# A new order of the batch loop's work on every engine of an early-fusion attention and expert kernel

**Trace summary.** How to read it: one execution, slowest core, us unless ns; L and a number is a source line. 1 busy time by engine, 2 the same in 40 slices (tenths; PEclk the granted TensorE clock), 3 DMA queues, 4 the chain that set the end, 5 groups by cost and what they waited for, 6 DMA issues and landing times. The chain is left out here.

```text
span 3430.2 us, 81090 instructions
## 1 busy us (share of the span) xinstructions
PE 2760.7 (80%) x21777; PEld 2126.7 (62%) x21777; DVE 2547.3 (74%) x11421; ACT 2484.9 (72%) x11137; POOL 2171.2 (63%) x4328
## 2 busy tenths in 40 slices
PE   4788888888888888888888888888888888756775
PEld 3566666666666666666666666666666666536664
DVE  1788888888888887888888888888878888722221
ACT  2988878888878887887888888878878888611111
POOL 3466766667667676676766766766667666635554
PEclk8799989999889998998998999989989998878887
DMA  2000100000000000000000000000000000017774
GB/s 57 16 18 19 23 17 21 18 23 22 15 22 20 17 22 19 22 19 19 22 16 21 23 19 20 21 19 20 18 22 23 18 15 19 12 48 176 181 178 90
DMA packets 184206, 118.99 MB, mean 35 GB/s; under 512 B 100304, under 2 KB 175244, under 8 KB 183724
## 3 DMA queue, kind: packets, MB, share of 16 engines
q1 hardware_dynamic: 149356, 94.33, 10.0%
q0 software_dynamic: 34368, 19.34, 3.8%
HBM read 66.81 MB, written 33.40 MB: 29 GB/s over the span
## 5 line engine op out<-in xcount | busy, mean ns | idle before, releaser
L843 ACT ACTIVATE JK<-S,thr 128x165 f32<-128x165 f32 x2688 | 1122.7, 430 | 3.3 <-POOL thr L608 1.7
L831 ACT ACTIVATE E<-bank,nb 128x165 f32<-128x165 f32 x1344 | 512.6, 402 | 208.8 <-DVE S L1030 156.5
L665 POOL DMA_INDIRECT slot_token<-TOKI,SLOT x512 | 538.3, 1051 | 191.9 <-issue 186.1
L646 POOL TENSOR_SCALAR X<-S,nt 128x165 f32<-128x165 f32 x1344 | 552.2, 428 | 36.0 <-DVE LIST L1105 18.1
L843 ACT ACTIVATION_READ_ACCUMULATOR JK<-S,thr 128x1 f32 x2688 | 534.0, 199 | 0.0
L1222 DVE SCALAR_TENSOR_TENSOR PR<-S,TV,E 128x165 f32<-128x165 f32 x1344 | 453.8, 396 | 0.2 <-issue 0.2
L1589 PE MATMUL bank<-IDENT,PR 128*128 128x128 f32 x1344 | 241.0, 298 | 262.5 <-ACT PTT L867 219.4
L1030 DVE TENSOR_SCALAR_CACHE_REDUCE S<-bank 128x165 f32<-128x165 f32 x1344 | 359.5, 322 | 103.7 <-PE bank L1576 44.5
L867 ACT ACTIVATE PTT<-bank 128x512 f32<-128x512 f32 x320 | 192.5, 602 | 233.8 <-remote 202.5
L1589 PEld LDWEIGHTS bank<-IDENT,PR 128*128 128x128 f32 x1344 | 162.4, 150 | 310.9 <-ACT PTT L867 241.8
L1105 DVE MAX8 LIST<-X 128x8 f32<-128x165 f32 x1344 | 346.3, 315 | 0.3 <-issue 0.3
(11 more groups left out here) (201 smaller groups left out, 6644.1 us busy)
## 6 DMA issues: line engine op xcount, KB each, us to landing
S<-in_w_gate SPq DMA_DIRECT2D x64, 192.0 KB
S<-in_w_up SPq DMA_DIRECT2D x64, 192.0 KB
E<-in_w_down SPq DMA_DIRECT2D x64, 192.0 KB
x_rows<-X SPq DMA_DIRECT2D x64, 160.0 KB
H<-in_txt SPq DMA_DIRECT2D x64, 128.0 KB
QA<-QT SPq DMA_DIRECT2D x512, 10.3 KB
QB<-QT SPq DMA_DIRECT2D x512, 10.3 KB
out<-OT SPq DMA_DIRECT2D x64, 128.0 KB
```

The source lines that it names most:

```text
L646: last = pool.tensor_scalar(X[n % DEEP][:, t % GROUP, :], S[r % 2][:, t, :], nt[r % 2][:, t:t + 1], DOWN, ALU.add, ALU.mult)
L665: pool.indirect_dma_start(slot_token, bass.IndirectOffsetOnAxis(SLOT[r % 2][:, 0, k:k + 1], 0), TOKI[r % 2][:, :], None, bounds_check=SLOT ...
L831: act.activation(E[r % 2][:, t, :], chunks(bS[g % 3], GROUP, T)[:, t % GROUP, :], ACT.Exp, bias=nb[:, t:t + 1], scale=-1.0, accum_out=sz[: ...
L843: act.activation(JK[:, t % 4, :], S[r % 2][:, t, :], ACT.Sign, bias=(t0, t1)[n][:, t:t + 1], scale=-1.0, accum_out=(c0, c1)[n][:, t:t + 1] ...
```

**Starting point.**

| | before |
|---|---|
| time, median of 3 runs | 3441.72 us (3440.73 to 3442.52) |
| profiled execution: its time, span | 3431.96 us, 3430.2 us |
| busy: PE, DVE, ACT, POOL | 2760.7, 2547.3, 2484.9, 2171.2 us |
| busy share: PE, DVE, ACT, POOL | 80%, 74%, 72%, 63% |
| mean granted TensorE clock | 0.892 |

**Reference program.**

```python
def reference(x, txt, ...):
    h = _L0_tok_ref(x, ...)                    # patches @ W + b, class token, positions, layernorm: 37 rows of 256
    h = jnp.concatenate([h, txt], axis=1)      # 64 batches of 165 rows of 256
    h = h + _L0_attn_ref(_layernorm(h, axis=-1), ...)
    h = h + _L0_ffn_ref(_layernorm(h, axis=-1), ...)
    return h

def _L0_attn_ref(x, W_qkv, b_qkv, W_out, b_out):   # 16 heads of 16
    ...
    scores = jnp.einsum('bhid,bhjd->bhij', q, k) * scale
    topk_scores, indices = jax.lax.top_k(scores, topk)      # topk = int(165 * 0.3) = 49 of 165
    masked = jnp.full_like(scores, -jnp.inf)
    masked = masked.at[bi, hi, ti, indices].set(topk_scores)
    attn = jax.nn.softmax(masked, axis=-1)
    out = jnp.einsum('bhij,bhjd->bhid', attn, v)
    ...
    return out @ W_out.T + b_out

def _moe_forward(x, router_w, w_gate, w_up, w_down, ws_gate_up, ws_down):   # 64 experts, 8 a token, capacity 128
    probs = jax.nn.softmax(x @ router_w.T, axis=-1)
    topk_w, topk_ids = jax.lax.top_k(probs, K)
    ...
    pos = jnp.cumsum(onehot, axis=0)[jnp.arange(N), flat_e] - 1
    valid = pos < C
    ...
    h = jax.nn.silu(g) * u
    y = jnp.einsum('ecf,efd->ecd', h, w_down).reshape(E * C, -1)
    ...
    gu = x @ ws_gate_up
    shared = jax.nn.silu(gu[:, :SF]) * gu[:, SF:] @ ws_down
    return routed + shared
```

**Patch.** No instruction is added, removed or resized. The lists of pieces in `iteration` of the five engines are put in another order. On TensorE `back_count` goes from behind `transposes(i - 2, 4)` to before `transposes(i - 2, 3)`, `back_down` goes ahead of `front_xt`, and `sure` and `front_embed` come earlier in the tail. On ScalarE `back_xt`, `front_q`, `back_weights` and `front_k` come earlier among the exponentials, and the first half of `count(i, r, 0)` later. On VectorE `back_norm`, `back_glu`, `back_glu2` and the router pieces from `back_top` to `back_slots2` come earlier, `back_ctx`, `back_ctx2` and `back_res` stand behind fewer mask tiles. On GpSimd `front_bias` and `front_scale` come earlier and `guess(i, r, 1)` stands behind one pair of slot writes and not two. On SyncE the stores go first and `pack` last.

```diff
--- before.py
+++ after.py
@@ -434,21 +434,20 @@
                     load_text(1, 1)
                     load_patches(1)
                     load_image(0, 0)
+                if has(i - 3):
+                    store_x(i - 3, (r - 3) % RING)
+                    store_out(i - 3, (r - 3) % RING)
                 if has(i + 1):
                     diagonal(i + 1, 0)
+                    diagonal(i + 1, 1)
+                if has(i + 2) and not (known(i) and i == -1):
+                    load_text(i + 2, (r + 2) % RING)
                 if trio(i + 7):
                     load_patches((i + 7) // PACKED)
-                if has(i + 1):
-                    diagonal(i + 1, 1)
-                if has(i - 3):
-                    store_x(i - 3, (r - 3) % RING)
-                    pack(i - 3, (r - 3) % RING)
-                if has(i + 2) and not (known(i) and i == -1):
-                    load_text(i + 2, (r + 2) % RING)
                 if has(i + 2):
                     load_image(i + 2, (r + 2) % RING)
                 if has(i - 3):
-                    store_out(i - 3, (r - 3) % RING)
+                    pack(i - 3, (r - 3) % RING)
 
             def load_expert(e, k):
 
@@ -709,41 +708,42 @@
                 if has(i - 1):
                     apart(i - 1, (r - 1) % RING, 2)
                     apart(i - 1, (r - 1) % RING, 3)
+                    apart(i - 1, (r - 1) % RING, 4)
+                if has(i + 1):
+                    front_bias(i + 1, (r + 1) % RING)
+                if has(i):
+                    guess(i, r, 0)
+                if has(i - 1):
+                    apart(i - 1, (r - 1) % RING, 5)
+                if trio(i + 4):
+                    front_scale((i + 4) // PACKED)
+                if has(i - 1):
+                    apart(i - 1, (r - 1) % RING, 6)
                 if has(i - 4):
                     back_tokens(i - 4, r)
-                if has(i - 1):
-                    apart(i - 1, (r - 1) % RING, 4)
-                if has(i):
-                    guess(i, r, 0)
-                if has(i - 1):
-                    apart(i - 1, (r - 1) % RING, 5)
-                    apart(i - 1, (r - 1) % RING, 6)
                 if True:
                     packed(i, 0)
-                if trio(i + 4):
-                    front_scale((i + 4) // PACKED)
-                if True:
                     packed(i, 1)
                 if has(i - 4):
                     back_slots(i - 4, r, 0, 2)
+                if True:
+                    packed(i, 2)
+                if has(i):
+                    guess(i, r, 1)
+                if has(i - 4):
                     back_slots(i - 4, r, 2, 4)
-                if has(i):
-                    guess(i, r, 1)
                 if has(i + 1):
-                    front_bias(i + 1, (r + 1) % RING)
                     front_center(i + 1)
                 if has(i):
                     refine(i, r, 0)
-                if trio(i + 4):
-                    front_affine((i + 4) // PACKED)
                 if has(i - 4):
                     back_slots(i - 4, r, 4, 6)
                 if has(i):
                     refine(i, r, 1)
                 if has(i - 4):
                     back_slots(i - 4, r, 6, 8)
-                if True:
-                    packed(i, 2)
+                if trio(i + 4):
+                    front_affine((i + 4) // PACKED)
                 if has(i):
                     refine2(i, r, 0)
                 if has(i - 2):
@@ -893,51 +893,52 @@
             def iteration(i, r):
                 if has(i):
                     exps(i, r, 0)
+                if has(i - 3):
+                    back_xt(i - 3)
+                if has(i):
                     exps(i, r, 1)
                 if has(i - 1):
                     third_count(i - 1, 0)
                 if has(i - 3):
-                    back_xt(i - 3)
+                    back_tanh(i - 3)
+                if has(i - 2):
+                    transposed(i - 2, 0)
                 if has(i - 1):
                     third_count(i - 1, 1)
-                if has(i - 2):
-                    transposed(i - 2, 0)
-                if has(i - 3):
-                    back_tanh(i - 3)
-                if has(i - 1):
                     third_count(i - 1, 2)
                 if has(i):
                     exps(i, r, 2)
-                    exps(i, r, 3)
-                    exps(i, r, 4)
-                if has(i - 2):
-                    transposed(i - 2, 1)
                 if has(i + 1):
                     front_xt(i + 1)
                 if has(i):
-                    count(i, r, 0, range(0, AHEAD))
-                if has(i - 2):
-                    transposed(i - 2, 2)
+                    exps(i, r, 3)
+                if has(i - 2):
+                    transposed(i - 2, 1)
+                if has(i):
+                    exps(i, r, 4)
                 if has(i + 1):
                     front_q(i + 1)
                 if has(i - 3):
                     back_weights(i - 3)
                 if has(i - 2):
+                    transposed(i - 2, 2)
+                if has(i):
+                    count(i, r, 0, range(0, AHEAD))
+                if has(i - 2):
                     transposed(i - 2, 3)
+                if has(i + 1):
+                    front_k(i + 1)
                 if has(i):
                     exps(i, r, 5)
                     exps(i, r, 6)
                 if has(i - 2):
                     transposed(i - 2, 4)
                 if has(i + 1):
-                    front_k(i + 1)
+                    front_v(i + 1, (r + 1) % RING)
                 if has(i - 2):
                     transposed(i - 2, 5)
                 if has(i):
                     count(i, r, 0, range(AHEAD, NT))
-                if has(i + 1):
-                    front_v(i + 1, (r + 1) % RING)
-                if has(i):
                     count(i, r, 1, range(0, AHEAD))
                     count(i, r, 1, range(AHEAD, NT))
 
@@ -1338,6 +1339,9 @@
                     front_embed2(0)
                 if has(i):
                     take(i, r, 0)
+                if has(i - 3):
+                    back_norm(i - 3, (r - 3) % RING)
+                if has(i):
                     take(i, r, 1)
                 if has(i + 1):
                     front_norm(i + 1, (r + 1) % RING)
@@ -1345,126 +1349,122 @@
                     front_embed((i + 4) // PACKED)
                 if has(i + 1):
                     front_norm_aggr(i + 1)
-                if has(i - 3):
-                    back_norm(i - 3, (r - 3) % RING)
                 if has(i):
                     take(i, r, 2)
-                    take(i, r, 3)
-                    take(i, r, 4)
                 if trio(i + 4):
                     front_embed_stats((i + 4) // PACKED)
+                    front_embed_aggr((i + 4) // PACKED)
+                if has(i):
+                    take(i, r, 3)
+                if has(i - 3):
+                    back_glu(i - 3)
+                    back_glu2(i - 3)
                 if has(i + 1):
                     front_norm2(i + 1, (r + 1) % RING)
-                if has(i - 3):
-                    back_glu(i - 3)
+                if has(i):
+                    take(i, r, 4)
                 if has(i - 1):
                     third_count(i - 1, 3)
                     side(i - 1, 0)
                 if has(i - 3):
-                    back_glu2(i - 3)
+                    back_out(i - 3, (r - 3) % RING)
                 if has(i - 1):
                     side2(i - 1, 0)
-                if trio(i + 4):
-                    front_embed_aggr((i + 4) // PACKED)
-                if has(i - 1):
+                    third_count(i - 1, 4)
                     one_side(i - 1, 0)
+                    side(i - 1, 1)
+                    nearest(i - 1, 0)
+                if has(i - 3):
+                    back_top(i - 3)
+                if has(i - 1):
                     one_side(i - 1, 1)
-                    nearest(i - 1, 0)
-                    third_count(i - 1, 4)
+                if has(i - 3):
+                    back_top2(i - 3)
+                if has(i - 1):
+                    side2(i - 1, 1)
                     nearest(i - 1, 1)
                 if has(i - 3):
-                    back_out(i - 3, (r - 3) % RING)
-                if has(i - 1):
-                    side(i - 1, 1)
+                    back_top3(i - 3)
+                if has(i - 1):
+                    third_count(i - 1, 5)
                     one_side(i - 1, 2)
-                    third_count(i - 1, 5)
-                    side2(i - 1, 1)
+                if has(i - 3):
+                    back_weights(i - 3)
+                if has(i):
+                    take(i, r, 5)
+                if has(i - 3):
+                    back_weights2(i - 3, (r - 3) % RING)
+                if has(i - 1):
                     third_count(i - 1, 6)
                 if has(i - 3):
-                    back_top(i - 3)
```

(225 more changed lines are left out.)

**Forecast.** The prediction read VectorE as the pace, with its own waits inside. Its terms, 2.8 + 1.0 - 2.4 = 1.4 us on 64 iterations, gave 90 us: about 3352 us, range 3240 to 3440.

**Effect.** Faster: a run takes 6.1% less time than it did.

| | before | changed |
|---|---|---|
| time, median of 8 runs each, taken side by side | 3441.22 us | 3233.53 us (3223.15 to 3245.41) |
| ratio | 1 | 0.9394 (0.9371 to 0.9416) |
| span of the profiled execution | 3430.2 us | 3247.4 us |
| one iteration of the loop, mean from 400 to 2700 us | 46.19 us | 42.84 us |

The last row is the mean distance between VectorE's reciprocals of the softmax sums, one an iteration, in that stretch of the trace. From the first of the 64 reciprocals to the last the changed loop is 184.6 us shorter, and the spans of the two profiled executions differ by 182.8 us: the gain lies in the loop.

A forecast was written before the change was run, and what follows sets the result against it.

The forecast's parts named there:

- VectorE as the pace, and a gain from its waits alone: In the loop: VectorE, busy 74%, sets the pace; no work is removed, so gain comes only from its waits.
- The wait for the counts goes, because TensorE counts ahead of a transpose: VectorE at `back_place`: its 3.0 us wait an iteration for TensorE's counts goes nearly whole, a gain of 2.8 us.
- VectorE's waits for the softmax sums and the weighted values come down by 1.0 us: VectorE's 2.0 us of these waits an iteration halve, as the context follows the transposes sooner: a 1.0 us gain.
- `back_glu` (the shared expert's gate) makes VectorE stand 2.4 us more: VectorE before `back_glu`: `back_xt` delays ScalarE's second group of exponentials, then scores and gate product; 2.4 us lost an iteration.

**Why the prediction was wrong: the direction held, the time and the reason did not.**

The main cause of the gain: the new order of the lists together shortens the loop's iteration from 46.2 to 42.8 us, and most of the gain is lost without GpSimd's new list. With GpSimd's old list and the other four new, the kernel took 0.981 of before (3380.2 us); with all five new 0.939 (3233.5 us). SyncE's list is worth nothing: with its old one the kernel took 3234.3 us.

What GpSimd's list changes shows in ScalarE's and VectorE's waits for results of TensorE whose recorded end was long past: 6.0 us an iteration before, 5.0 with GpSimd's old list and the rest new, 1.8 with all new. They come with GpSimd's indirect writes: before, all 49 of ScalarE's in the stretch read ended 1.5 to 3 us after the start of the last write of a run of five or six. With the writes of the loop replaced by memsets of about the same length, all else in the loop as before, the kernel before took 0.910 (3133.1 us), and these waits were gone. That writes delay the hand-over is shown; that GpSimd's new list gains by where it puts them is argued from these waits. ScalarE's exponentials also stand 0.6 us an iteration less for GpSimd's own results with the new list.

- **VectorE as the pace, and a gain from its waits alone.** Not shown. VectorE's busy time stayed (2547.3 to 2551.6 us) and its waits fell from 7.5 to 4.0 us an iteration, as much as the iteration shortened (3.35 us in that stretch). But this holds for every engine whose busy time stays: ScalarE's waits fell from 7.98 to 4.65 us in the same way. So the terms below are a count of VectorE's waits and not of causes.
- **The wait for the counts goes, because TensorE counts ahead of a transpose.** The wait went whole, 3.1 us an iteration. But with the count moved alone the kernel took 0.982 of before, about 60 us less and a third of what the prediction gave it (2.8 us on 64 iterations, 179 us): the wait passed on to the mask and the softmax sums. The early count is needed, as the changed kernel with the count put back took 1.068 of before; it is not enough. That the size came out near is luck. The step that failed is the cause put behind the wait. TensorE stood 4.33 us before a transpose until ScalarE emptied a bank, and the prediction stopped there; ScalarE was idle for 4.43 us itself at that very copy, with the transposes recorded as done, while GpSimd issued a run of indirect writes. Who ends a wait may be waiting too, and has to be followed one step further back.
- **VectorE's waits for the softmax sums and the weighted values come down by 1.0 us.** Right in sign, too large: both waits together fell from 2.6 to 1.9 us an iteration.
- **`back_glu` (the shared expert's gate) makes VectorE stand 2.4 us more.** The term of the sum that was mis-sized most: 0.84 us, with the product behind it. The estimate put the gate product behind the scores that need the second group of exponentials; in the new list of TensorE it stands ahead of them, and the trace shows it start at 1415.52 us and the scores behind it at 1417.77.
- **The list of GpSimd had no term.** GpSimd was busy 63% of the span and was put at nothing without a reason, yet with the other four lists new its list makes the difference between 0.981 and 0.939.
- **The sum.** The prediction's 2.8 + 1.0 - 2.4 gave 1.4 us an iteration and 3352 us; the measured waits are 3.1 for the count, 0.7 for sums and values, -0.8 for `back_glu` and 0.5 for the score drains, 3.5 us in the stretch read, and the kernel took 3233.5 us, 6.5 us below the range's lower end of 3240.

The two lists that were tried alone do harm: only TensorE's new took 1.202 of before, only ScalarE's 1.103. The new lists of TensorE, ScalarE and VectorE together, with GpSimd and SyncE as before, took 0.988. GpSimd's new list and VectorE's were not tried alone.

What stays open: why TensorE's results reach the other engines late beside these writes, and how much of the gain of GpSimd's list comes from shorter runs of writes and how much from what stands beside them. Shorter runs alone are not it: with the count put back in the changed kernel no run was longer than five, and such waits were 7.0 us an iteration. The run without writes takes away their issue and their traffic at once. It also frees TensorE of pauses: the granted clock of the loop, a mean of 0.91 of the upper level of 2.4 GHz before, was 0.95 in the changed kernel and 0.98 there, and no run holds the clock apart.

Two statements of the Trainium skill bear on the first question without settling it. Its page "Perfetto Trace Analysis", "Tensor Engine Instruction (MATMUL, LD_WEIGHTS)", says that a matmul's recorded end is computed and not observed; the trace agrees so far that a read of TensorE's bank began 4.47 us after the recorded end (1428.26 to 1432.73 us). Its page "Runtime: NRT & Kernel Launch", section "Instruction fetch mechanics", says that engines fetch instructions by DMA in 16 KiB blocks; the trace agrees in size, as one instruction queue moved 2.74 MB in 167 packets, 16.4 KB each. It does not point to a late fetch as the cause. The late rises of TensorE's semaphores in the kernel before fall on 129 moments, and only 3 of these came within 1 us after a packet of that queue and 11 after one of the other instruction queue, no more than chance gives (7 and 13 of 129). But 67 came within 0.2 us after a packet of the indirect writes, where chance gives 12.

**What to carry to other kernels.**

When two engines wait for each other, follow the chain until an instruction's record ends the wait; if none does, look at what else ran then and ended with it, engines that are "off the path" included. Do not take GpSimd's indirect writes as free for engines that wait for TensorE: price them by a run in which they are replaced by idle work of the same length. Lists of several engines that were ordered together are judged together: half of a new order can be slower than either whole.

**What was not expected of the hardware.**

Indirect writes of GpSimd cost the engines beside them, not only GpSimd: 4.43 us of ScalarE at one copy, with the data recorded as ready, and 5.2 us of a 46.2 us iteration in all, with what the clock gave back in it (0.91 to 0.98), at a mean DMA share of 0.08.
